# A decoder on one core: halving the last cross attention, the first group's tokens and the last group's experts, with part of the expert weighting on ScalarE

## The chip, the cores and the metric

The kernel runs on one core of a Trainium2 chip. TensorE (PE), VectorE (DVE), ScalarE (ACT), GpSimd (POOL) and SyncE (SP) each execute their own queue in order and wait for each other on semaphores. The metric is the device time of one execution in microseconds (us); the median of three runs counts.

## The reference

The input is x (128 sequences of 64 tokens, 128 features), a context of the same shape and a mask. Two layers follow each other, each of a self attention, a cross attention and a feed-forward part, with a residual and a layer norm after every part:

```
x = _layernorm(x + _L0_attn_ref(x, ...))        # 16 heads of 64, causal
x = _layernorm(x + _L0_xattn_ref(x, ctx, ...))  # 16 heads of 8
x = _layernorm(x + _L0_ffn_ref(x, ...))         # xq = clip(xn*128/gamma); y = xq @ w_q * (gamma*beta/128)
x = _layernorm(x + _L1_attn_ref(x, ...))        # scores = latent @ latent.T, rank 64
x = _layernorm(x + _L1_xattn_ref(ctx, x, ...))  # queries from the tokens, keys of ctx and tokens, RMS norm of q and k
x = _layernorm(x + _L1_ffn_ref(x, ...))         # 8 experts, top 2, y = sum_e cw[e] * (x @ We[e].T + be[e])
```

In the feed-forward part of layer 0, gamma is the maximum of |xn| over all tokens of all sequences. So nothing behind it can start before the last token has passed the first two parts.

## The kernel before

The 8192 tokens are 16 groups (G) of 512, a group four tiles of 128 tokens. `pass_a(b, a, x)` runs the first two parts as a pipeline over groups: input norm of group b, self attention of group a, cross attention of group x. `last_cross(15)` is the cross attention of the last group alone. Behind it stands the global maximum. `pass_b(f, m, n)` is the pipeline of the other four parts: feed-forward and rank-64 attention of group n, second cross attention of group m, experts of group f. It begins with group 0 alone as n, and `finish(15)` is the experts of the last group alone. At three places one group is alone: around `last_cross`, in the first call of `pass_b`, and from the end of its last call to the end of the program.

Each engine's code lists the steps in the order of its queue, so this order is fixed. A step waits with `wait_ge` on the signal of the step that it needs. PSUM has five tensors: pa, pb and pc of 1024 columns (two banks each), pd and pe of one bank.

What the change touches, by lines of the kernel before:

- The last `pass_a(None, 15, 14)`. PE projects the self attention of group 15 tile by tile into pd (`project`, L499) and signals `o_made` after the fourth tile. DVE adds the residual (`sum_x1`, L1702), makes the norm's statistics, ACT the reciprocal root (`root`, two instructions, L1152 and L1153), DVE x1 (L1653). ACT keeps the z of each tile for the projection (`keep_z`, L1110) and last of all takes a root of group 14 (`stat3`). DVE masks the context's values (`keep_vx`, L1683), POOL adds their bias (`bias_vx`, L1492).
- `last_cross` (from L595): PE transposes the four tiles of x1, ACT copies them to tx (L1221), PE makes queries of 512 columns, ACT keeps them (L1224), and then come scores, exponentials and weighted values by tiles. DVE takes the maximum of the scores and subtracts it (`shift_x`, L1781 and L1784). At its end POOL and DVE normalise y for the maximum (L1547 to L1551 and L1841 to L1847).
- `pass_b(None, None, 0)`: thirteen steps of group 0, each on 512 tokens, one after the other through one bank, pe: quantise (L1892), product (L709), sum and norm, transposition, latents, values, scores, softmax, transposition, attention, projection, sum and norm, second norm, transposition (kept by L1269), and then the queries of the second cross attention (L790).
- The end of `pass_b(14, 15, None)` and `finish` (L1040, L1445, L2119): `project_y` (L893) of four tiles into pa, sum and norm (L2112), x5, its transposition, gates (L1055), top two and their weights (L2155 to L2172), the experts' products of a tile in 1024 columns of PSUM (L1047), and `mix`, which for each tile multiplies eight experts' 128 columns by the token's weight and adds them up on DVE, one instruction for each (L2132).

## Time and profile before

| what | us |
|---|---|
| three runs | 2606.55, 2612.11, 2612.18 |
| median | 2612.11 |
| the profiled execution's own time | 2607.93 |
| its span, first to last instruction | 2606.1 |
| PE busy | 2430.5 (93%) |
| DVE busy | 1829.6 (70%) |
| ACT busy | 1354.8 (52%) |
| POOL busy | 559.5 (21%) |
| mean granted TensorE clock | 0.983 of full |

The span is cut in 40 slices in the page's second part. PE is busy for nine tenths or more in nearly all of them and at the full granted clock; the exceptions are the first slice, slices 15 and 16 (from 915 to 1040 us: the end of the first stage, the maximum and the first group of the second) and the last. The busy share of the whole span therefore says little of the three places. They are read in the list of instructions in order of time, with the window view for the clock.

### The profile page before, as it was taken

To read this page: it belongs to the slowest core of one execution; us is meant where nothing else is said; L and a number is where in the kernel's file an instruction comes from. 1 tells how busy PE (TensorE), PEld (TensorE's weight loads), DVE (VectorE), ACT (ScalarE), POOL (GpSimd) and SP (SyncE) were. 2 spreads that over 40 slices of the span, in tenths; PEclk is the share of its full clock that TensorE was granted. 3 is DMA by queue.
4 is the path that set the end of the run, shared out by engine and by line. 5 is a ranking of instruction groups with operands and counts; after the bars stand their busy time and mean duration, and the time that the engine had idled before them with its cause. 6 is when DMAs were issued, how large, how long until landed. Compare 5 with 4: busy or idle time off the path is not lost.

```text
span 2606.1 us, 74548 instructions
## 1 busy us (share of the span) xinstructions
PE 2430.5 (93%) x32626; PEld 1570.3 (60%) x32626; DVE 1829.6 (70%) x4237; ACT 1354.8 (52%) x2355; POOL 559.5 (21%) x504
## 2 busy tenths in 40 slices
PE   7999999999999985899999999999999999999996
PEld 4666666666666653466566566566565565565654
DVE  4787778888878875566676676676676676676655
ACT  3555555555555542554555555555555555555552
POOL 1232222322322322221121122122122122122010
PEclk9999999999999996999999999999999999999998
DMA  2000000000000000000000000000000000000000
GB/s 75 10 10 14 10 10 10 11 10 10 10 10 14 10 34 21 5 2 10 1 10 10 1 10 10 2 10 10 2 10 10 2 10 9 2 10 9 2 5 10
DMA packets 29268, 28.25 MB, mean 11 GB/s; under 512 B 1288, under 2 KB 26128, under 8 KB 28560
## 3 DMA queue, kind: packets, MB, share of 16 engines
q1 hardware_dynamic: 28944, 23.47, 3.0%
q8 instruction: 259, 4.24, 0.7%
q14 instruction: 65, 0.53, 0.1%
HBM read 19.27 MB, written 4.19 MB: 9 GB/s over the span
## 4 chain that ended last, share of the span: by engine, by line
PE 67%; DVE 26%; ACT 4%; issue 2%; POOL 0%; DMA 0%; SPq 0%; DVEq 0%; POOLq 0%; ACTq 0%
PE pa L839 7%; PE pb L874 5%; PE pa L893 4%; PE pc L810 4%; PE pe L934 4%; PE pc L859 3%; PE pd L885 3%; PE pd L499 3%; PE pa L432 3%; PE pc L436 2%; PE pd L822 2%; PE pb L525 2%; PE pc L471 2%; PE pa L450 2%; PE pc L790 2%; DVE st L1942 2%
## 5 line engine op out<-in xcount | busy, mean ns | idle before, releaser
L1594 POOL TENSOR_TENSOR sq<-kt 128x512 f32<-128x512 f32 x128 | 133.4, 1042 | 666.1 <-ACT kt L1312 491.9
L1501 POOL TENSOR_TENSOR va<-va,small 128x1024 f32<-128x1024 f32 x64 | 121.9, 1904 | 574.4 <-DVE small L1679 574.4
L839 PE MATMUL pa<-wts,vblk 128*128 128x512 f32 x512 | 244.2, 599 | 0.0
L1960 DVE TENSOR_TENSOR st<-pc,small 128x1024 f32<-128x1024 f32 x128 | 155.8, 1217 | 74.5 <-PE pc L859 50.9
L1333 ACT ACTIVATE st<-st,small 128x1024 f32<-128x1024 f32 x128 | 146.7, 1146 | 116.0 <-DVE st L1960 116.0
L2015 DVE SCALAR_TENSOR_TENSOR y<-pe,small,y 128x128 f32<-128x128 f32 x420 | 147.2, 351 | 75.4 <-PE pe L934 62.6
L859 PEld LDWEIGHTS pc<-qt,kt 64*64 64x64 f32 x8192 | 131.1, 134 | 73.6 <-issue 46.4
L1327 ACT ACTIVATE va<-pa 128x1024 f32<-128x1024 f32 x128 | 129.8, 1014 | 67.5 <-PE pa L839 65.5
L874 PE MATMUL pb<-va,st 128*64 128x65 f32 x4096 | 151.6, 225 | 11.9 <-DVE sq L1971 11.4
L839 PEld LDWEIGHTS pa<-wts,vblk 128*128 128x128 f32 x512 | 93.0, 190 | 113.4 <-issue 98.0
L874 PEld LDWEIGHTS pb<-va,st 128*64 128x64 f32 x4096 | 134.2, 137 | 41.3 <-issue 18.9
L1659 DVE TENSOR_SCALAR kt<-pc,wts 128x512 f32<-128x512 f32 x128 | 93.6, 739 | 89.3 <-PE pc L436 89.2
L859 PE MATMUL pc<-qt,kt 64*64 64x64 f32 x8192 | 148.7, 221 | 3.3 <-DVE st L1960 1.9
L1931 DVE TENSOR_REDUCE small<-va 128x16 f32<-128x1024 f32 x64 | 77.7, 1214 | 89.5 <-ACT va L1289 89.5
L432 PE MATMUL pa<-tT,wts 128*128 128x512 f32 x256 | 135.7, 612 | 1.3 <-DMA wts<-weights_a 1.2
L450 PE MATMUL pa<-wts,tT 128*128 128x512 f32 x256 | 126.6, 618 | 9.5 <-ACT zt L1110 9.4
L1339 ACT ACTIVATE zt<-pd 128x512 f32<-128x512 f32 x128 | 75.8, 592 | 114.1 <-PE pd L885 114.1
L810 PE MATMUL pb<-vblk,wts 128*128 128x512 f32 x256 | 133.8, 605 | 0.0
L934 PE MATMUL pe<-wts,tx 128*128 128x512 f32 x240 | 133.0, 636 | 0.0
L436 PE MATMUL pc<-tT,wts 128*128 128x512 f32 x256 | 132.2, 598 | 0.6 <-DVE kt L1659 0.6
L810 PE MATMUL pc<-vblk,wts 128*128 128x512 f32 x256 | 127.3, 606 | 5.6 <-ACT kt L1312 5.6
L499 PE MATMUL pd<-wts,zt 128*128 128x128 f32 x1024 | 129.5, 280 | 0.0
(358 smaller groups left out, 5276.7 us busy)
## 6 DMA issues: line engine op xcount, KB each, us to landing
x_in<-x SPq DMA_DIRECT2D x16, 256.0 KB, 2.9
c_in<-ctx_t SPq DMA_DIRECT2D x16, 256.0 KB, 2.7
c_in<-ctx SPq DMA_DIRECT2D x16, 256.0 KB, 3.1
out<-zx SPq DMA_DIRECT2D x15, 256.0 KB, 2.4
wts<-weights_b SPq DMA_DIRECT2D x1, 2048.0 KB
wts<-weights_a SPq DMA_DIRECT2D x1, 1032.0 KB, 7.8
wts<-weights_a SPq DMA_DIRECT2D x1, 1024.0 KB, 9.5
wts<-weights_a SPq DMA_DIRECT2D x1, 961.0 KB
```

The lines of the kernel that those rows point to most:

```text
L432: pe.matmul(pa[:, 512 * (p % 2):512 * (p % 2) + 512], w("q0", P * p, P * p + P), tT[:, :], start=True, stop=True).then_inc(q_made.sem, 1)
L436: pe.matmul(pc[:, 512 * (p % 2):512 * (p % 2) + 512], w("k0", P * p, P * p + P), tT[:, :], start=True, stop=True).then_inc(k_made.sem, 1)
L450: last = pe.matmul(pa[:, 512 * c:512 * c + 512], tT[:, t * P:(t + 1) * P], w("v0", 512 * c, 512 * c + 512), start=True, stop=True)
L499: last = pe.matmul(pd[:, t * P:t * P + P], zta[t % 2][:, p, :], w("o0", P * p, P * p + P), start=(p == 0), stop=(p == NP - 1))
L810: pe.matmul((pb, pc)[c][:, 512 * (p % 2):512 * (p % 2) + 512], w("yk", P * p, P * p + P), kvt[:, 4 * c:4 * c + 4, :], start=True, stop=Tru ...
L839: last = pe.matmul(pa[:, 512 * h:512 * h + 512], kvt[:, b, :], w("yv", 512 * h, 512 * h + 512), start=True, stop=True)
L859: last = pe.matmul(pc[S * half:S * half + S, col:col + S], kt[r, p, keys_at:keys_at + S], qt[r, p, S * b:S * b + S], start=True, stop=True)
L874: last = pe.matmul(pb[S * e:S * e + S, at:at + DH + 1], pr[:, NP * e + p, :], vy[:, b % 2, 2 * p + e, :], start=True, stop=True)
L934: pe.matmul(pe_[:, :], tx[:, t * P:(t + 1) * P], w("exp", 512 * c, 512 * c + 512), start=True, stop=True).then_inc(e_made.sem, 1)
L1333: act.activation(st[:, b % 2, :], st[:, b % 2, :], ACT.Exp, bias=mbl[:, b:b + 1]).then_inc(yp_ready.sem, 1)
L1960: dve.tensor_tensor(st[:, b % 2, :].rearrange("p (e a n) -> p e a n", e=2, n=S), pc[:, :].rearrange("p (e a n) -> p e a n", e=2, n=S), by_ ...
L2015: last = dve.scalar_tensor_tensor(y[:, t, :], made, weight, y[:, t, :], ALU.mult, ALU.add)
```

## The change

Signals of the three places count two halves (two tiles each) for the group concerned: `halved` signals have one count more from group 1 on.

- Last `pass_a`: tiles 2 and 3 of the projection go to pc. After two tiles PE signals `o_made`. Sum, root, x1, transposition, copy and queries of each half are instructions of their own. The first half's stand inside the last `pass_a`, the second half's partly behind the first scores in `last_cross`. DVE's and ACT's steps of group 14 move behind the first half's.
- In `last_cross` pa and pc change places. Tile 2 of y is normalised on DVE together with tile 3, no longer on POOL.
- `first_tokens(0)` takes the steps of group 0 out of `pass_b(None, None, 0)`. Each step is two instructions or two sets, of 256 columns; half 0 uses pb, half 1 pa, alternating between their two banks.
- End: tiles 2 and 3 of `project_y` go to pc, and sum, norm, x5, transposition, gates and weights go by halves (banks pe and pd). Tiles 0 and 2 keep `mix`. For tiles 1 and 3 ACT multiplies the eight experts' columns by their weights into st (`weigh`), and DVE adds the eight up with one reduction (`gather`).
- The loops of all calls are written out. In the other passes each engine's instructions stand in the order that they had.

DVE at the end of the last `pass_a`, before (res is the self attention's sum of group 15, resx the cross attention's of group 14, vblk the masked values, state the x2 of group 14):

```order
L1743 TENSOR_TENSOR resx<-pe,xbx 128x512
L1644 BN_STATS small<-resx 128x6 x4
L1647 BN_AGGR small<-small 128x2 x4
L1683 TENSOR_TENSOR vblk<-pb,cst 128x64x16
L1702 TENSOR_TENSOR res<-pd,xb 128x512
L1644 BN_STATS small<-res 128x6 x4
L1647 BN_AGGR small<-small 128x2 x4
L1653 TENSOR_SCALAR x<-res,small 128x128 x4
L1653 TENSOR_SCALAR state<-resx,small 128x128 x4
L1644 BN_STATS small<-state 128x6 x4
L1647 BN_AGGR fstat<-small 128x2 x4
```

The same place after, up to the start of the second half's sum (L2156 is the sum of group 14, L2069 its x2):

```order
L2127 TENSOR_TENSOR res<-pd,xb 128x256
L2129 BN_STATS small<-res 128x6 x2
L2132 BN_AGGR small<-small 128x2 x2
L2099 TENSOR_TENSOR vblk<-pb,cst 128x64x16
L2139 TENSOR_SCALAR x<-res,small 128x128 x2
L2156 TENSOR_TENSOR resx<-pe,xbx 128x512
L2060 BN_STATS small<-resx 128x6 x4
L2063 BN_AGGR small<-small 128x2 x4
L2069 TENSOR_SCALAR state<-resx,small 128x128 x4
L2060 BN_STATS small<-state 128x6 x4
L2063 BN_AGGR fstat<-small 128x2 x4
L2127 TENSOR_TENSOR res<-pc,xb 128x256
```

The first half's sum stands ahead of the masking now and its x1 right behind it; the second half's sum comes behind all of group 14.

PE at the same place, before (L389 are transpositions of x1, L660 the queries, L616 scores, L624 transpositions of the exponentials):

```order
L489 MATMUL pa<-st,va 64x64 x32
L499 MATMUL pd<-wts,zt 128x128 x16
L389 MATMUL pe<-cst,x 128x128 x4
L660 MATMUL pe<-tx,wts 128x512
L616 MATMUL pb<-sq,kq 64x256 x8
L616 MATMUL pc<-sq,kq 64x256 x8
L616 MATMUL pa<-sq,kq 64x256 x8
L624 MATMUL pb<-cst,stx 128x128 x8
```

And after:

```order
L504 MATMUL pa<-st,va 64x64 x32
L399 MATMUL pd<-cst,x 128x128 x2
L517 MATMUL pc<-wts,zt 128x128 x8
L405 MATMUL pd<-tx,wts 128x256
L517 MATMUL pc<-wts,zt 128x128 x8
L678 MATMUL pb<-sq,kq 64x256 x8
L678 MATMUL pa<-sq,kq 64x256 x8
L399 MATMUL pc<-cst,x 128x128 x2
L405 MATMUL pc<-tx,wts 128x256
L686 MATMUL pb<-cst,stx 128x128 x8
L678 MATMUL pc<-sq,kq 64x256 x8
```

The first half's transposition and queries lie between the projections of tiles 2 and 3, and the third tile's scores come behind the first tile's transposition.

ACT in `finish`, before, with the first of four pairs of roots of x6:

```order
L1448 ACTIVATE small<-small,cst 128x4
L1449 ACTIVATE small<-small 128x4
L1451 ACTIVATE tx<-pe 128x512
L1453 ACTIVATE small<-small 128x4
L1455 ACTIVATE kq<-pe 8x512
L1458 ACTIVATE small<-small,cst 128x1
L1459 ACTIVATE small<-small 128x1
```

And after (L1831 is `weigh`, pa holds tile 1's experts and pb tile 3's):

```order
L1815 ACTIVATE tx<-pe 128x256
L1591 ACTIVATE small<-small,cst 128x2
L1592 ACTIVATE small<-small 128x2
L1820 ACTIVATE small<-small 128x2
L1815 ACTIVATE tx<-pd 128x256
L1825 ACTIVATE kq<-pe 8x256
L1831 ACTIVATE st<-pa,small 128x128 x8
L1820 ACTIVATE small<-small 128x2
L1825 ACTIVATE kq<-pd 8x256
L1837 ACTIVATE small<-small,cst 128x1
L1838 ACTIVATE small<-small 128x1
L1831 ACTIVATE st<-pb,small 128x128 x8
```

Both `weigh` stand in one queue with the second half's gap and the roots: the second ahead of tile 1's root, the first ahead of the second half's gap.

The core of the diff:

```diff
 class Signal:
-        return g * self.per + (n + self.lead)
+        return g * self.per + (n + self.lead) + (self.first if g > 0 else 0)
 # PE
+            def turn_half(x, half, bank):
+                pe.wait_ge(x1_ready.sem, x1_ready.at(x, half + 1))
+                for t in (2 * half, 2 * half + 1):
+                    last = pe.transpose(bank[:, t * P:(t + 1) * P], x1[:, t, :], ident)
+                last.then_inc(x1_turned.sem, 1)
+            def queries_half(x, half, bank):
+                columns = slice(2 * P * half, 2 * P * half + 2 * P)
+                pe.wait_ge(x1t_ready.sem, x1t_ready.at(x, half + 1))
+                pe.matmul(bank[:, columns], w("xq"), tx[:, columns], start=True, stop=True).then_inc(qx_made.sem, 1)
...
+                    bank = pc if b is None and t >= 2 else pd
+                    if b is None and t == 2:
+                        pe.wait_ge(s_shifted.sem, s_shifted.at(a, TILES))
...
+                if b is None:
+                    turn_half(a, 0, pd)
+                if a is not None:
+                    project(2)
+                if b is None:
+                    queries_half(a, 0, pd)
...
+                quantised(0)
+                quantised(1)
+                turn_x3(0)
+                turn_x3(1)
+                latents_1(0)
+                latents_1(1)
+                values_1(0)
+                values_1(1)
+                turn_cn()
+                scores_1(0)
+                scores_1(1)
...
-                turn(pe_, x5, x5_turned)
...
+                gate(0, pe_)
+                experts(0, pb)
+                experts(1, pa)
+                turn_last(f, 1, pd)
+                gate(1, pd)
+                turn_cw(0, pe_)
+                expert_bias(0, pe_)
+                experts(2, pc)
+                turn_cw(1, pd)
+                expert_bias(1, pd)
+                experts(3, pb)
 # ACT, last pass_a, last_cross and finish
+                if b is None:
+                    root_half(own, a, 0)
+                    keep_half(a, 0, pd)
+                if a is not None:
+                    keep_z(3)
...
+                if b is None:
+                    queries_half(a, 0, pd)
...
+                root_half(own, x, 1)
+                keep_half(x, 1, pc)
                 exps_x(0)
+                queries_half(x, 1, pc)
                 keep_px(0)
...
+                def weigh(t, bank, slot):
+                    act.wait_ge(cw_ready.sem, cw_ready.at(f, t // 2 + 1))
+                    act.wait_ge(e_made.sem, e_made.at(f, t + 1))
+                    for e in range(E8):
+                        last = act.activation(st[:, slot, D * e:D * e + D], bank[:, D * e:D * e + D], ACT.Copy,
+                                              scale=cw[:, t, e:e + 1])
+                    last.then_inc(e_weighed.sem, 1)
 # DVE
+                if b is None:
+                    sum_half(0, pd)
+                    keep_vx()
+                    make_half(0)
+                if x is not None:
+                    sum_x2()
...
+                def gather(t, slot, count):
+                    dve.wait_ge(e_weighed.sem, count)
+                    parts = st[:, slot, :].rearrange("p (e c) -> p c e", c=D)
+                    own(dve.tensor_reduce(y[:, t, :], parts, AX.X, ALU.add))
...
+                make_x5(0)
+                sum_last(own, f, 1, pc)
+                top_gates(0, pe_)
+                make_x5(1)
+                gate_weights(0)
+                mix(0, pb, 1)
+                top_gates(1, pd)
+                sum_bias(0, pe_)
+                gate_weights(1)
+                gather(1, 0, 1)
+                add_up(0, 1)
+                mix(2, pc, 2)
+                sum_bias(1, pd)
+                apply(0)
+                apply(1)
+                add_up(2)
+                gather(3, 1, 2)
+                add_up(3)
+                apply(2)
+                apply(3)
```

## Rows read from the trace of the kernel before

**Rows 1.** Busy time of each engine by stretch; PEclk is the granted clock.

```profile
1060.00:2400.00 1340.00, 1297.29 (x15634) 813.46 (x15633) 901.21 (x2494) 735.41 (x1299) 242.24 (x252) 1.00 0.03 7
...
972.00:980.00 8.00, 3.75 (x18) 1.40 (x19) 1.97 (x12) 2.44 (x5) 5.19 (x6) 0.51 0.29 125
...
1010.00:1020.00 10.00, 3.46 (x13) 2.78 (x14) 5.91 (x26) 1.10 (x3) 1.27 (x1) 0.50 0.00 0
...
2576.00:2590.00 14.00, 12.16 (x33) 6.56 (x34) 6.66 (x35) 1.39 (x3) 0.00 (x0) 0.63 0.00 1
```

**Rows 2.** Instructions in order of time, end of first stage: start, us, engine, line.

```profile
959.94 1.97 PE L406 MATMUL pb<-wts,c_in 128*64 128x128 f32 x32
...
960.15 0.25 DVE L1679 RECIPROCAL small<-small 128x16 f32<-128x16 f32 x1
...
964.02 3.84 PE L499 MATMUL pd<-wts,zt 128*128 128x128 f32 x32
...
967.89 0.69 DVE L1702 TENSOR_TENSOR res<-pd,xb 128x512 f32<-128x512 f32 x1 [1.74 <-PE pd L499]
...
974.01 0.30 ACT L1152 ACTIVATE small<-fstat,cst 128x4 f32<-128x4 f32 x1 [3.53 <-DVE fstat L1647]
...
974.45 0.58 ACT L1221 ACTIVATE tx<-pe 128x512 f32<-128x512 f32 x1
...
980.75 1.23 DVE L1781 TENSOR_REDUCE small<-pb 128x16 f32<-128x1024 f32 x1 [6.71 <-PE pb L616]
...
992.72 1.05 ACT L1200 ACTIVATE stx<-stx 128x1024 f32<-128x1024 f32 x1
```

**Rows 3.** The same view: DVE beside POOL's addition, and without it.

```profile
906.14 3.02 DVE L1653 TENSOR_SCALAR state<-resx,small 128x128 f32<-128x128 f32 x4
906.30 2.25 POOL L1492 TENSOR_TENSOR vblk<-vblk,fold 128x1024 f32<-128x1024 f32 x1 [3.85 <-DVE vblk L1683]
...
971.54 1.11 DVE L1653 TENSOR_SCALAR state<-resx,small 128x128 f32<-128x128 f32 x4
```

**Rows 4.** The same view: pieces of 256 columns in the cross attention's end.

```profile
996.07 0.38 ACT L1212 ACTIVATE tx<-pc 128x256 f32<-128x256 f32 x1
...
997.25 0.42 DVE L1810 TENSOR_TENSOR resx<-pc,xbx 128x256 f32<-128x256 f32 x1 [2.54 <-PE pc L652]
...
998.23 0.25 DVE L1802 BATCH_NORM_AGGREGATE small<-small 128x2 f32<-128x6 f32 x2
```

**Rows 5.** The same view: the last group's y ahead of the maximum.

```profile
1004.82 0.72 POOL L1551 TENSOR_TENSOR y<-y,wts_ab 128x256 f32<-128x256 f32 x1
...
1008.16 0.17 DVE L1861 TENSOR_REDUCE small<-small 128x1 f32<-128x18 f32 x1
```

**Rows 6.** The same view: start, first product and end of group 0's steps.

```profile
1010.56 0.75 DVE L1892 TENSOR_SCALAR tT<-pe,small 128x512 f32<-128x512 f32 x1
...
1011.83 2.08 PE L709 MATMUL pe<-wq,tT 128*128 128x128 f32 x8 [2.27 <-DVE tT L1893]
...
1046.74 3.78 PE L790 MATMUL pc<-wts,kq 128*128 128x512 f32 x4 [0.87 <-ACT kq L1269]
```

**Rows 7.** The same view: the program's end; and four scaled pieces on ACT.

```profile
902.48 1.28 ACT L1093 ACTIVATE nrm<-x_in,small 128x128 f32<-128x128 f32 x4
...
2569.59 3.74 PE L893 MATMUL pa<-wts,zt 128*128 128x128 f32 x32
...
2577.15 1.12 PE L389 MATMUL pe<-cst,x_in 128*128 128x128 f32 x4 [3.82 <-DVE x_in L2151]
...
2580.86 0.19 DVE L2155 COPY small<-pd 128x32 f32<-128x32 f32 x1 [3.77 <-PE pd L1055]
...
2584.94 2.67 DVE L2132 SCALAR_TENSOR_TENSOR y<-pb,small,y 128x128 f32<-128x128 f32 x7
...
2590.68 0.69 DVE L2176 TENSOR_TENSOR resx<-pe,x_in 128x512 f32<-128x512 f32 x1 [3.08 <-PE pe L1067]
...
2603.82 0.35 DVE L2146 TENSOR_SCALAR zx<-y,small 128x128 f32<-128x128 f32 x1 [0.37 <-ACT small L1459]
```

More of the change, by code:

```diff
@@ new lines, in pass_a @@
+                if a is not None:
+                    queries_keys(7)
+                    values(0)
+                if x is not None:
+                    turn_x(0)
+                if a is not None:
+                    scores(0)
+                if x is not None:
+                    scores_x(1)
+                    attend_x(0)
+                if a is not None:
+                    values(1)
+                    context_keys()
+                if x is not None:
+                    turn_x(1)
@@ new lines, in pass_a @@
+                if a is not None:
+                    scores(1)
+                if x is not None:
+                    scores_x(2)
+                if a is not None:
+                    attend(0)
+                if x is not None:
+                    attend_x(1)
+                if a is not None:
+                    values(2)
+                if x is not None:
+                    turn_x(2)
+                if a is not None:
+                    scores(2)
+                if x is not None:
+                    scores_x(3)
@@ new lines, in pass_a @@
+                if a is not None:
+                    attend(1)
+                if x is not None:
+                    attend_x(2)
+                if a is not None:
+                    project(0)
+                    values(3)
+                if x is not None:
+                    turn_x(3)
+                if a is not None:
+                    scores(3)
+                    attend(2)
+                if x is not None:
+                    attend_x(3)
+                if a is not None:
+                    project(1)
@@ L688, in pass_b, with turn_last @@
+            def turn_last(f, half, bank):
+                pe.wait_ge(x5_ready.sem, x5_ready.at(f, half + 1))
+                for t in (2 * half, 2 * half + 1):
+                    last = pe.transpose(bank[:, t * P:(t + 1) * P], x5[:, t, :], ident)
+                last.then_inc(x5_turned.sem, 1)
             def pass_b(f, m, n):
@@ L1256, in pass_b, with x5_root @@
+            def x5_root(own, f, half):
+                some = slice(2 * half, 2 * half + 2)
+                act.wait_ge(x5_stat.sem, x5_stat.at(f, half + 1))
+                own(act.activation(lnv[:, some], mv[:, some, 1], ACT.Ln, bias=k("eps5")))
+                act.activation(rstd[:, some], lnv[:, some], ACT.Exp, scale=-0.5).then_inc(x5_rstd.sem, 1)
             def pass_b(f, m, n):
@@ L1434, in pass_b @@
+                if m is not None:
+                    keep_z(6)
+                if m is not None and n is None:
+                    x5_root(own, m, 0)
+                if m is not None:
+                    keep_z(7)
                 if n is not None:
@@ L1459, in finish @@
                     act.activation(rstd[:, t:t + 1], lnv[:, t:t + 1], ACT.Exp, scale=-0.5).then_inc(x6_rstd.sem, 1)
+                keep_x5t(0, pe_)
+                x5_root(own, f, 1)
+                gap(0)
+                keep_x5t(1, pd)
+                keep_cwt(0, pe_)
+                weigh(1, pa, 0)
+                gap(1)
+                keep_cwt(1, pd)
+                x6_root(0)
+                weigh(3, pb, 1)
+                for t in range(1, TILES):
+                    x6_root(t)
                 own.done()
@@ new lines, in sum_last @@
+            def sum_last(own, m, half, bank):
+                tiles = (2 * half, 2 * half + 1)
+                some = slice(2 * half, 2 * half + 2)
+                dve.wait_ge(yo_made.sem, yo_made.at(m, half + 1))
+                dve.wait_ge(x4b_ready.sem, x4b_ready.at(m, 1))
+                if half == 0:
+                    dve.wait_ge(x6_ready.sem, x6_ready.at(m - 1, 1))
+                made = bank[:, 2 * P * half:2 * P * half + 2 * P].rearrange("p (t c) -> p t c", c=D)
+                own(dve.tensor_tensor(resx[:, some, :], made, xbx[:, some, :], ALU.add))
+                for t in tiles:
+                    last = dve.bn_stats(stats[:, t, :], resx[:, t, :])
+                own(last)
+                for t in tiles:
+                    last = dve.bn_aggr(mv[:, t, :], stats[:, t, :])
+                last.then_inc(x5_stat.sem, 1)
@@ L2080, in pass_b @@
                     mix(5)
[L2081 removed]
+                if m is not None and n is not None:
                     sum_x4()
@@ L2124, in mix, with sum_bias @@
+                def sum_bias(half, bank):
+                    some = slice(2 * half, 2 * half + 2)
+                    dve.wait_ge(be_made.sem, be_made.at(f, half + 1))
+                    made = bank[:, 2 * P * half:2 * P * half + 2 * P].rearrange("p (t c) -> p t c", c=D)
+                    own(dve.tensor_tensor(resx[:, some, :], made, x5[:, some, :], ALU.add))
+                def mix(t, bank, count):
+                    dve.wait_ge(cw_ready.sem, cw_ready.at(f, t // 2 + 1))
                     dve.wait_ge(e_made.sem, e_made.at(f, t + 1))
```

1327 lines of the change are left out of this document (865 added, 462 removed).

## The prediction

> **What bounds the kernel now.** First I read the window view. Over the long stretch from 1060 to 2400 us PE is busy for 1297 of 1340 us at the full clock [rows 1]; what goes on there is bound by PE, and the change leaves the order there as it is. At three places PE is far from busy and its granted clock is 0.50 to 0.63, so at or near the lower level, 1.2 GHz [rows 1]. There the list of instructions in order of time shows a chain in which one engine works and the others wait.
>
> The end of the first stage: the last projection ends at 967.9, and the first scores' maximum starts on DVE at 980.75, 12.9 us later [rows 2]. In this chain ACT's copy of the transposed x1 starts only at 974.45, behind two roots of group 14 that wait for DVE [rows 2]. Group 0's tokens: 36.2 us from 1010.56 to 1046.74, one step at a time [rows 6]. The end: from the last projection, about 2573.3, to the last norm, 2604.2, 30.8 us [rows 7].
>
> **Lengths of the pieces.** A DVE addition from PSUM takes 0.69 for 512 columns [rows 2] and 0.42 for 256 [rows 4]. So halving an instruction costs 0.15 us more for the pair, and sum with statistics of a half takes 1.23 (997.25 to 998.48) [rows 4]. An ACT copy of 256 takes 0.38 [rows 4], two roots about 0.5 (0.44 between the starts of the first root and of the copy behind them [rows 2]). At the lower clock four tiles' product takes 2.08 [rows 6], which I halve to 1.04 and add 0.15; a pair of transpositions is half of 1.12 and as much again, 0.7 [rows 7]. At the full clock I take 0.4.
>
> **First place.** Half 0 needs only the second projection, and PE is past it when the context's product starts at 959.94 [rows 2]; DVE is free of its softmax at 960.4 [rows 2], so sum and statistics end at 961.6. The context's product ends at 961.9 [rows 2]; masking, 1024 columns as the maximum's 1.23 [rows 2], takes about 1.2, to 963.15. Now POOL starts its addition of 2.2 us on the masked values, and DVE's x1 runs beside it. In an earlier pass the same pair stands: four such instructions beside it take 3.02 instead of 1.11 [rows 3], one of them waiting for POOL's end. The bounds are 0.6 and 2.5; I take 2.5, since the row has the same two instructions in the same sequence. x1 of half 0 is there at 965.6. The Trainium skill's GPSIMD Engine Reference, section Key points, says that POOL shares its SBUF interfaces with DVE and that they contend when DVE runs in a two-port mode or has two SBUF inputs; the trace agrees with 3.02 against 1.11. By that rule group 0's x3 beside POOL's residual would pay too, which no row shows; by the row alone the sum below would be 0.5 us less.
>
> Transposition to 966.05, copy to 966.5, and behind the copy on ACT the z of the last tile (1024 columns, about 1.05 like the exponential's [rows 2]), which waits some 2.4 us more than before; PE covers that with the third projection until 967.8 and the queries (0.6). The fourth projection ends at 970.0, 2.1 later than before. ACT has half 0's queries by 969.15, so the first scores stand at 971.1. DVE does group 14's sum and x2 until 970.5, half 1's sum until 971.75, ACT the root, DVE x1 until 973.0 (0.65 beside POOL, whose instructions of one input delay it little). The maximum starts at 973.1, 7.65 earlier than 980.75.
>
> Part of that is given back. The third tile's scores need half 1's queries, and ACT keeps these behind the first exponential: maximum and subtraction (2 x 1.23) end at 975.55, the exponential takes 1.05, the queries twice 0.38, so 977.4. Then scores at 1.1 (full clock) or 2.0 (lower; the kernel before had 0.51 from 972 to 980 [rows 1]). The last exponential, 992.72 before [rows 2], stands at 985.5 or 986.4: 7.2 or 6.3 earlier. I take 6.8.
>
> y of the maximum: POOL's second half ends at 1005.54 and DVE went on to 1008.16 behind a third tile of POOL's [rows 5]. Now four DVE instructions of 256 columns at 0.42 to 0.47 follow 1005.54, to 1007.4: 0.7 more. First place: 7.5.
>
> **Second place,** from quantising (0). DVE quantises both halves by 1.6; PE has the first product at 2.0, the second at 2.9. DVE is the slower one: two sums and statistics until 4.5, two x3 until 6.2 (0.5 of it beside POOL). Transposed copies at 6.3 and 7.3. PE then has latents, values, context and scores of both halves back to back: the scores end at 12.2 and 13.3. Two shifts (0.9 each) and exponentials, then DVE's two softmaxes (1.1 each) until 16.4. Transposition, attention and projection: the first half passes while the second is a step behind; the projections are done at 19.8 and 20.8. DVE sums to 22.4, makes x4 with new statistics (1.45 each) to 25.3, the second norm to 26.5. The first half's copy ends at 27.1, and the queries, which need only it at first, start there: 9.0 less than 36.2 [rows 6]. All PE steps stand at the lower clock here, as in the trace [rows 1]; if it rises in the dense part from 6 to 13, 0.9 more.
>
> **Third place.** The first two projections now feed DVE at 2566.75, and x5 of half 0 is there at 2570.3. Its transposition on PE and ACT's root cost nothing: the last z goes by in the time that PE spends on the third projection, pulled ahead of it. The fourth ends as before, about 2573.4. The gates start there at once, and experts of tiles 0 and 1 follow. In the trace PE waited 3.82 for x_in, and its transpositions took 1.12 [rows 7]; now it has no such gap, and I count full clock until 2577.7. Top two and weights of four tiles take DVE 3.1 before (from 2580.86 to 2583.9, 1.0 ahead of the 2.67 row [rows 7]); they are some twenty small instructions of which only eight are by tile, so I count 2.65 for two tiles, 1.5 and 1.15. DVE: sum of half 1 to 2574.7, first half's top two, x5 of half 1 to 2576.85, weights, `mix` of tile 0 from 2578.05 (before 2584.55, ahead of the 2.67 row [rows 7]) to 2581.1. Then comes what was not between the tiles before: second half's top two, bias (0.42), weights, to 2584.2. It takes the place of DVE's wait of 3.08 and the bias sum of 0.69 [rows 7].
>
> `weigh` on ACT is eight pieces; four take 1.28 [rows 7], so eight about 2.4. The first ends at 2582.6. `gather` reads 1024 elements per partition in strides; the nearest row is the reduction of 1024 at 1.23 [rows 2], bounds 0.7 and 2.5, since no row has the stride. So tile 1 takes DVE 1.6 with its addition in place of the 2.67 and one more such instruction, and with statistics both tiles are done at 2586.75. `mix` of tile 2 to 2589.85. Tile 3's experts need the second half's weights and end at 2587.7 (full) or 2589.4 (lower clock); the second `weigh` ends at 2590.2 or 2591.9, and tile 1's root waits behind it, and so does DVE with apply. The end comes at 2595.2 or 2596.75 instead of 2604.17 [rows 7]: 9.0 or 7.4. I take 8.2.
>
> **Sum.** 7.5 + 9.0 + 8.2 = 24.7. The profiled execution took 2607.93, which gives 2583.2. It lies 4.2 below the median of the runs, two of which are at 2612 and one at 2606.6; I add 0.8 and forecast 2584.
>
> **Rivals.**
> - *The halves don't overlap.* If each step passes both halves on together, each split pair costs 0.15. Some 30 of them in group 0's chain give +4.5 there, the first place keeps 2 (ACT's copy no longer behind group 14), the third keeps 3 by `weigh`: 2607. For it speaks that the second place alternates two engines with one of them often the slower; against it that each half has a count of its own on each signal and that DVE's piece lasts as long as PE's. The Trainium skill's VectorE: DVE Perf Modes, section The TRN2 errata, speaks for it: it says that each instruction pays a fixed part and advises pieces of 512 elements or more. The rows agree on a fixed part, 0.15, but the idle time it competes with is larger. Chance 0.05.
> - *The lower clock reaches the experts.* Then tiles 0 and 1 end at 2581.3, half 1's gates and so all behind them come 3.6 later: third place 4.6, first 6.7, together 20.3: 2588. Against it: by the working above PE has no gap over 0.3 us from the third projection to 2577. Chance 0.13.
> - *POOL holds nothing up and the clock rises early.* First place 9, second 9.9, third 9.0: 2580. Chance 0.07.
> - *Slower: another rhythm of the middle passes.* They start 16 us earlier but with POOL and DVE in another relation. A fourfold DVE instruction beside POOL's addition costs 1.9 more [rows 3]. If two more of them in each of the 14 full passes came to stand so, with PE waiting, that is 53 us: 2637. It decides from 24.7 / 14 = 1.8 us a pass on, so from one such pair in each, since PE has only 3% idle there [rows 1]. Against it: each engine's order there is the same, and PE, not DVE, sets the pace. Chance 0.05.
>
> My forecast has 0.70, with a range of its own from 2578 to 2591. For 8 in 10 I take 2576 to 2594, which holds the third rival and the second, a stride in `gather` twice as dear, and the 5 us between the runs.
>
> This kernel can be told from no change at about 0.3%, 8 us. Faster by more: 0.91 (the forecast, the second and third rival, and a part of the first); within: 0.05; slower: 0.04.
>
> **What would show it.** The maximum's row in `last_cross` at 973; x1 of half 0 at 2.5 us for two instructions beside POOL; group 0's queries 27 us behind its quantising; PE at the full clock in tiles 0 and 1's experts, `mix` of tile 0 about 4.7 us behind the last projection; eight pieces of `weigh` in 2.4 and `gather` in 1.2. I am wrong if the passes between 1060 and 2560 change by more than a few us, or if one of the three places gains less than 4.

## The result, and the profile after

| | before | after |
|---|---|---|
| median of the runs, us | 2610.45 (4 runs, 2606.55 to 2612.18) | 2580.51 (4 runs, 2578.66 to 2580.89) |
| the profiled execution's span | 2606.1 | 2578.8 |

The ratio is 0.9888, with a 95% interval from 0.9872 to 0.9904: 1.1% faster. The forecast was 2584, with a range from 2576 to 2594. It was counted from a median of 2612.11; a fourth run of the kernel before has since moved that to 2610.45.

The 27.3 us between the two spans are split at six starts or ends that both programs have: the start of the context's product (the last L406 before, L421 after), of the quantising of group 0, of its queries and of the last group's first projection, the end of the last projection, and the last norm's end.

| stretch, us | before | after | difference | forecast |
|---|---|---|---|---|
| start to the context's product | 959.94 | 958.54 | -1.40 | 0 |
| to the quantising: first place | 50.62 | 42.56 | -8.06 | -7.5 |
| to the queries: second place | 36.18 | 25.17 | -11.01 | -9.0 |
| to the last group's projection: the passes between | 1516.27 | 1516.46 | +0.19 | 0 |
| to the end of the last projection | 10.32 | 10.37 | +0.05 | 0 |
| to the end of the last norm: third place | 30.84 | 23.74 | -7.10 | -8.2 |

The instructions after, in order of time, first at the first place (columns as in [rows 2]):

```profile
958.54 1.97 PE L421 MATMUL pb<-wts,c_in 128*64 128x128 f32 x32
...
961.69 2.50 DVE L2139 TENSOR_SCALAR x<-res,small 128x128 f32<-128x128 f32 x2
961.86 2.25 POOL L1884 TENSOR_TENSOR vblk<-vblk,fold 128x1024 f32<-128x1024 f32 x1 [0.88 <-DVE vblk L2099]
...
971.43 1.19 DVE L2255 TENSOR_REDUCE small<-pb 128x16 f32<-128x1024 f32 x1
...
977.64 1.23 DVE L2255 TENSOR_REDUCE small<-pc 128x16 f32<-128x1024 f32 x1 [1.38 <-PE pc L678]
...
984.21 1.05 ACT L1477 ACTIVATE stx<-stx 128x1024 f32<-128x1024 f32 x1
...
998.69 0.17 DVE L2338 TENSOR_REDUCE small<-small 128x1 f32<-128x18 f32 x1
```

The maximum starts 12.9 us behind the context's product, against 20.8 [rows 2]. x1 of half 0 costs 2.50 beside POOL, as in [rows 3]. The third maximum waits 1.38 us for scores, and the last exponential is 7.1 earlier than before.

The second place, the same view:

```profile
1001.10 0.48 DVE L2383 TENSOR_SCALAR tT<-pe,small 128x256 f32<-128x256 f32 x1
...
1005.60 1.78 DVE L2368 TENSOR_SCALAR x<-res,small 128x128 f32<-128x128 f32 x4
...
1008.97 1.06 PE L777 MATMUL pa<-tT,wts 128*64 128x256 f32 x2
...
1010.83 0.61 PE L783 MATMUL pa<-wts,tT 128*128 128x128 f32 x4
...
1018.36 1.06 PE L821 MATMUL pb<-wts,kq 128*128 128x128 f32 x4
...
1024.30 1.28 DVE L2368 TENSOR_SCALAR nrm<-kq,small 128x128 f32<-128x128 f32 x4
...
1026.27 3.78 PE L961 MATMUL pc<-wts,kq 128*128 128x512 f32 x4
```

Four products of 128x128 take 0.61 at 1010.83 and, at the lower level, 1.06 at 1018.36: in this execution the clock rose in the dense part and fell again before the projection. The window view of after, for the middle and for places two and three:

```profile
1040.00:2380.00 1340.00, 1297.81 (x15636) 813.54 (x15634) 901.49 (x2494) 735.45 (x1299) 242.04 (x252) 1.00 0.03 7
1001.00:1010.00 9.00, 5.32 (x17) 3.10 (x17) 7.42 (x31) 2.65 (x9) 1.45 (x2) 0.50 0.00 1
...
1010.00:1013.00 3.00, 3.00 (x21) 2.55 (x21) 0.64 (x3) 1.92 (x4) 0.00 (x0) 0.89 0.30 87
1013.00:1020.00 7.00, 4.34 (x24) 3.77 (x23) 3.67 (x12) 2.55 (x6) 0.00 (x0) 0.82 0.00 0
...
2557.00:2563.00 6.00, 4.81 (x16) 1.89 (x14) 5.34 (x27) 2.96 (x11) 0.00 (x0) 0.78 0.01 3
2563.00:2570.00 7.00, 5.52 (x10) 2.19 (x10) 6.54 (x19) 1.32 (x5) 0.00 (x0) 0.50 0.00 0
```

In the middle every engine is busy for the same time as in [rows 1], within 0.6 us. The end, in order of time:

```profile
2551.05 2.05 PE L1069 MATMUL pc<-wts,zt 128*128 128x128 f32 x16 [0.47 <-ACT zt L1677]
...
2555.10 1.88 PE L1292 MATMUL pa<-wts,tx 128*128 128x512 f32 x4
...
2557.33 0.35 DVE L2798 TENSOR_SCALAR y<-pb,small 128x128 f32<-128x128 f32 x1
...
2558.84 2.09 ACT L1831 ACTIVATE st<-pa,small 128x128 f32<-128x128 f32 x8
...
2559.62 3.13 PE L1292 MATMUL pc<-wts,tx 128*128 128x512 f32 x4
...
2563.33 1.87 DVE L2809 TENSOR_REDUCE y<-st 128x128 f32<-128x1024 f32 x1
...
2565.67 3.78 PE L1292 MATMUL pb<-wts,tx 128*128 128x512 f32 x4
...
2569.55 2.18 ACT L1831 ACTIVATE st<-pb,small 128x128 f32<-128x128 f32 x8 [2.58 <-PE pb L1292]
...
2572.18 0.35 DVE L2824 TENSOR_SCALAR zx<-y,small 128x128 f32<-128x128 f32 x1 [1.93 <-ACT small L1838]
...
2573.18 1.84 DVE L2809 TENSOR_REDUCE y<-st 128x128 f32<-128x1024 f32 x1
...
2576.49 0.35 DVE L2824 TENSOR_SCALAR zx<-y,small 128x128 f32<-128x128 f32 x1 [0.37 <-ACT small L1838]
```

Tile 3's experts stand behind the second half's weights on PE and run at the lower clock (3.78 for what takes tile 1's 1.88 at the full level), so `weigh` of tile 3 is late, tile 1's root stands behind it on ACT, and DVE waits 1.93 for that root. The reduction in `gather` takes 1.87 and 1.84.

### The profile page after: what moved, and what is told of

Its sections match the earlier page's. It is cut to its first block, busy times and chain, and to the rows that moved or that the text cites. A ratio compares the mean times of both kernels' runs of the same rounds, so it can differ in the third digit from the quotient of the medians.

```text
span 2578.8 us, 74627 instructions
## 1 busy us (share of the span) xinstructions
PE 2427.6 (94%) x32631; PEld 1567.1 (61%) x32631; DVE 1835.2 (71%) x4249; ACT 1364.0 (53%) x2394; POOL 557.7 (22%) x503
## 4 chain that ended last, share of the span: by engine, by line
PE 67%; DVE 26%; ACT 4%; issue 2%; POOL 0%; DMA 0%; SPq 0%; DVEq 0%; POOLq 0%; ACTq 0%
PE pa L1012 7%; PE pb L1047 5%; PE pa L1069 4%; PE pc L983 4%; PE pe L1110 4%; PE pc L1032 3%; PE pd L1058 3%; PE pa L447 3%; PE pd L517 3%; PE pc L451 2%; PE pd L995 2%; PE pb L543 2%; PE pc L486 2%; PE pa L465 2%; PE pc L961 2%; DVE st L2545 2%
## 5 line engine op out<-in xcount | busy, mean ns | idle before, releaser
L1665 ACT ACTIVATE va<-pa 128x1024 f32<-128x1024 f32 x128 | 129.8, 1014 | 67.8 <-PE pa L1012 65.6
```

## The experiments

Stretches of each run as in the table above, from the profiled execution, and the times of the runs:

| run | to the quantising | to the queries | end | median, us (range) | ratio to before |
|---|---|---|---|---|---|
| after | 42.56 | 25.17 | 23.74 | 2580.51 | 0.9888 |
| e8_same | 42.76 | 26.22 | 23.74 | 2581.05 (2579.97 to 2585.47) | 0.9899, 0.9882 to 0.9915 |
| e1_in_step | 42.33 | 38.85 | 21.73 | 2591.94 (2591.69 to 2593.13) | 0.9940, 0.9923 to 0.9956 |
| e2_x1_first | 41.01 | 26.25 | 23.73 | 2580.37, one run | |
| e3_experts_first | 42.32 | 26.81 | 21.73 | 2580.38, one run | |
| e4_flat_gather | 42.90 | 26.30 | 23.10 | 2580.49, one run | |
| e5_all_mix | 42.95 | 26.33 | 24.10 | 2582.94, one run | |
| e6_queries_first | 47.14 | 26.66 | 22.56 | 2584.89, one run | |
| e11_queries_again | 47.38 | 26.42 | 22.58 | 2580.73 (2579.71 to 2583.93) | 0.9887, 0.9870 to 0.9904 |
| e7_together | 40.94 | 26.19 | 20.41 | 2577.18 (2575.17 to 2579.15) | 0.9880, 0.9864 to 0.9897 |
| e10_busy | 41.87 | 22.77 | 20.41 | 2571.50 (2571.23 to 2571.95) | 0.9853, 0.9837 to 0.9870 |
| e12_busy_cross | 39.95 | 22.77 | 20.42 | 2571.09 (2570.39 to 2572.95) | 0.9854, 0.9837 to 0.9872 |
| e13_only_busy | 42.11 | 22.77 | 21.73 | 2574.93 (2574.64 to 2575.62) | 0.9869, 0.9852 to 0.9885 |

**e1_in_step: is it the overlap of the halves?** In `first_tokens` all waits on PE, ACT, POOL and DVE (except within one DVE step) like

```diff
-                    pe.wait_ge(x3_ready.sem, x3_ready.at(n, half + 1))
+                    pe.wait_ge(x3_ready.sem, x3_ready.at(n, 2))
```

> The changed kernel, but in group 0's steps every wait for a half waits for both halves; banks, instructions and their order stay. From the quantising to the queries the changed kernel took 25.2 us, the kernel before 36.2. Theory (the gain is one half's PE step lying beside the other half's DVE or ACT step): the stretch is 35 to 40 us, the program 10 to 15 us longer than the changed kernel. Rival (the gain is that separate banks or shorter pieces save waiting by themselves): 25 to 28 us.

Measured 38.85, from the first to the second of these lines of its list in order of time; the third shows the clock at its end:

```profile
1000.37 0.48 DVE L2383 TENSOR_SCALAR tT<-pe,small 128x256 f32<-128x256 f32 x1
...
1039.22 3.78 PE L961 MATMUL pc<-wts,kq 128*128 128x512 f32 x4 [0.65 <-ACT kq L1546]
...
2578.08 1.98 PE L1292 MATMUL pb<-wts,tx 128*128 128x512 f32 x4
```

The separate banks and halves alone cost 2.7 against the 36.18 of before; the gain is the overlap. Against the 25.2 to 26.8 of the profiles that have these steps unchanged it makes 12.0 to 13.7, with what the clock adds where PE's steps lie dense. The runs' median grew by 11.4 only, mainly because tile 3's experts ran at the full clock here, 1.98, and the end took 21.73 with no edit there.

**e2_x1_first: what does POOL hold up?**

```diff
                     sum_half(0, pd)
+                    make_half(0)
                     keep_vx()
-                    make_half(0)
```

> The changed kernel, but DVE makes x1 of half 0 ahead of masking the context's values, so that it doesn't lie beside POOL's addition. In the changed kernel x1 took 2.50 us and the maximum's start in the last cross attention was 12.9 us behind the start of the context's product. Theory (POOL holds up the normalisation, which reads SBUF alone, and not the addition that reads PSUM and comes beside it now): x1 0.6, the addition of group 14 0.7, the maximum 11.5 us behind the context's product. Rival (POOL holds up whatever DVE does beside it): the addition takes 2 us or more, and the maximum comes 12.5 us behind it or later.

```profile
960.82 0.64 DVE L2139 TENSOR_SCALAR x<-res,small 128x128 f32<-128x128 f32 x2 [0.60 <-ACT small L1320]
...
962.52 0.68 DVE L2156 TENSOR_TENSOR resx<-pe,xbx 128x512 f32<-128x512 f32 x1
962.67 2.23 POOL L1884 TENSOR_TENSOR vblk<-vblk,fold 128x1024 f32<-128x1024 f32 x1 [1.55 <-DVE vblk L2099]
...
969.82 1.19 DVE L2255 TENSOR_REDUCE small<-pb 128x16 f32<-128x1024 f32 x1
...
973.41 1.97 PE L686 MATMUL pb<-cst,stx 128*128 128x128 f32 x8 [1.87 <-ACT stx L1477]
```

The theory holds: x1 0.64, the addition that reads PSUM 0.68 beside POOL, the maximum 11.1 behind the context's product instead of 12.9. At the quantising 1.55 of these 1.8 are left, 41.01 against 42.56; the other profiles with this place unchanged have 42.3 to 43.0. PE's first transposition took 1.97 here, at the lower clock, against 1.09 in the first profile of the changed kernel, but the unaltered program has 1.97 there too in e8, so the edit needn't be the reason. The Trainium skill's SBUF — State Buffer, section Who interferes with whom, says that a DVE instruction with at most one SBUF input outside the two-port modes doesn't contend with GpSimd; the trace agrees, 0.68.

**e3_experts_first: the order at the end.**

```diff
                 experts(2, pc)
+                experts(3, pb)
                 turn_cw(1, pd)
                 expert_bias(1, pd)
-                experts(3, pb)
 # ACT
                 x6_root(0)
+                x6_root(1)
                 weigh(3, pb, 1)
-                for t in range(1, TILES):
+                for t in range(2, TILES):
```

> The changed kernel, but in the end PE computes tile 3's experts ahead of the transposition and bias of the second half's weights, and ACT takes tile 1's root ahead of weighing tile 3. In the changed kernel the last norm ended 23.7 us behind the last projection, and DVE waited 1.9 us for tile 1's root. Theory (the order in PE's and ACT's queues made tile 3 late): experts of tile 3 start 2.9 earlier and the stretch is 21.6. Rival (DVE's own chain or the later bias sets the end): 23.2 or more, the second half's bias addition waiting 1 us or more.

21.73, as the theory said, and DVE no longer waits for a root. But e1 had 21.73 with the old order, since the clock was full at tile 3's experts there, and in e3 it was full too. So this run doesn't tell the order from the clock. Three later kernels with this order help: in e7, e10 and e12 tile 3's experts took 2.69, 2.07 and 2.25, DVE didn't wait for a root, and the end was 20.4 each time. So far the end doesn't depend on the clock with this order; no profile of it had these experts wholly at the lower level (3.78).

**e4_flat_gather: the price of the stride.**

```diff
+                    spread = st[:, slot, :].rearrange("p (c e) -> p e c", e=E8)
-                        last = act.activation(st[:, slot, D * e:D * e + D], bank[:, D * e:D * e + D], ACT.Copy,
+                        last = act.activation(spread[:, e, :], bank[:, D * e:D * e + D], ACT.Copy,
 # gather
-                    parts = st[:, slot, :].rearrange("p (e c) -> p c e", c=D)
+                    parts = st[:, slot, :].rearrange("p (c e) -> p c e", e=E8)
```

> The changed kernel, but ACT writes the weighted experts with the expert innermost, so that DVE's reduction of eight reads neighbours and ACT writes in strides. The reduction took 1.87 and 1.84 us, a reduction of 1024 to 16 sums takes 1.23, eight weighted pieces took 2.09 and 2.18. Theory (the stride in reading costs): the reduction 1.2 to 1.3, ACT's eight 2.1, tile 2's experts are mixed 0.6 earlier. Rival (128 sums cost more than 16, whatever the layout): 1.8 again. Second rival (the stride costs on the writing side as well): the reduction 1.2, ACT's eight 2.7 or more.

```profile
2559.39 2.22 ACT L1832 ACTIVATE st<-pa,small 128x128 f32<-128x128 f32 x8
...
2563.89 1.21 DVE L2810 TENSOR_REDUCE y<-st 128x128 f32<-128x1024 f32 x1
```

The first theory: the stride cost DVE 0.66 for 1024 elements, the number of sums nothing; on ACT it costs 0.13 for eight pieces. The Trainium skill's Vector Engine (DVE) Microarchitecture Reference, section Measured stream behaviour on trn2, says for another operation, of two inputs, that hopping at every element costs about 0.65 of a cycle per element at 0.96 GHz; an estimate from that is 0.69 for 1024, and the trace agrees with 0.66.

**e5_all_mix: what `weigh` is worth.** The two `weigh` are left out, and DVE runs `mix(1, pa, 2)` and `mix(3, pb, 4)` in place of the two `gather`.

> The changed kernel, but DVE mixes the experts of all four tiles and ACT weighs none. From the last projection's end to the last norm's end the changed kernel took 23.7 us when tile 3's experts ran at the lower clock (DVE waited 1.9 us for tile 1's root) and 21.7 in another run, with the same end, when they ran at the full clock and DVE didn't wait. Theory (a mix costs DVE 3.05 where the reduction costs 1.85, and DVE never waits): 24.1 to 24.4 at either clock, so the weighting on ACT is worth 0.6 at the lower clock and 2.4 at the full one. Rival (without the weighting the tiles follow each other as in the kernel before): 26 or more.

24.10, as expected: a mix costs 1.2 more than the strided reduction, twice, but DVE doesn't wait. So the weighting on ACT gave 0.4 where the clock was low (23.74). Where it was full (21.73) it gave 2.4 if the four mixes end at 24.10 there too, which no run shows: tile 3's experts took 3.78 in e5.

**e6_queries_first and e11_queries_again.**

```diff
+                queries_half(x, 1, pc)
                 exps_x(0)
-                queries_half(x, 1, pc)
 # PE
+                scores_x(2)
                 turn_x(0)
-                scores_x(2)
```

> The changed kernel, but in the last cross attention ACT keeps the second half's queries ahead of the first exponential, and PE makes the third tile's scores ahead of the first tile's transposition. In the changed kernel the last exponential started 25.7 us behind the context's product (25.4 to 25.9 in three runs with the same first stage), DVE idle 1.4 us ahead of the third maximum. Theory (the queries' place in ACT's queue delays the third tile): no idle time there, 24.2 to 24.6. Rival (the delayed transposition of the first tile makes the fourth tile's scores late instead): 25.5 or more, with the idle time ahead of the fourth maximum.

Windows of e6:

```profile
971.00:979.00 8.00, 3.45 (x30) 2.06 (x31) 7.65 (x10) 4.52 (x7) 7.84 (x10) 1.00 0.55 229
980.00:990.00 10.00, 10.00 (x127) 8.71 (x124) 4.01 (x8) 3.87 (x4) 2.72 (x3) 0.52 0.01 2
990.00:1000.00 10.00, 7.04 (x51) 5.43 (x49) 5.75 (x26) 4.01 (x14) 1.19 (x2) 0.50 0.18 41
```

The third maximum started at 976.56 without idle time, as the theory said, and the fourth waited 1.79 for its scores, as the rival said. What decided in this profile was neither: the clock stayed full until about 980, while the changed kernel has its lower stretch from about 976.5 to 980 and the full level after it (its transpositions take 1.94 at 978.17 and 1.09 at 982.16). In e6 the level was low from 980 on, where PE is busy for all of the 10 us. The last exponential came 27.15 behind the context's product, the quantising 4.6 later than in the changed kernel. The edit was run again:

> The kernel with the second half's queries ahead of the first exponential once more. In its first run the third maximum followed without idle time, but the granted clock was at the lower level from 980 to 1010 and the quantising started 47.1 us behind the context's product instead of 42.6; the program took 2584.9. Theory (the order of the queries makes PE's work sparse enough just where the clock falls, so that it stays low): 46 to 48 again, the runs' median at 2583 to 2586. Rival (the long stretch at the lower clock was that one execution's): 41 to 42, the median at or below the changed kernel's 2580.5 to 2581.

The profiled execution had the same long stretch, 47.38. But it is the longest of the four runs, 2583.93, and the others took 2579.71 to 2581.00. So the long stretch came in both profiles and probably not in every execution; how often is open.

**e8_same.**

> The changed kernel once more, unaltered. Theory (the moment at which TensorE's granted clock changes differs from execution to execution, and with it the sizes of the second and third place): group 0's steps 25.2 to 27 us, the end 21.7 to 23.8, the program 2578 to 2583. Rival (a kernel's stretches repeat to 0.2 us, and the differences so far came from the edits): 25.2 and 23.7 again.

Second place 26.22 instead of 25.17 for the same program: the clock rose a little later in group 0's steps and fell before the transposition behind the softmax. The other runs with these steps unchanged took 26.2 to 26.8. The end was 23.74 again. So of the second place's 11.0 about one us was that execution's. The longest of these four runs, 2585.47, has no profile.

**e7_together.** The edits of e2, e3 and e4 in one kernel.

> The changed kernel with three edits: x1 of half 0 ahead of the masking; tile 3's experts ahead of the second half's weights' transposition and tile 1's root ahead of the weighing; the weighted experts written with the expert innermost. Theory (each takes away a part of the chain): the quantising starts 41.0 behind the context's product instead of 42.6, the end is 20.4 to 20.8 instead of 21.7 to 23.7, the program 2 to 4 us shorter than the changed kernel in the same rounds. Rival (PE comes to the same work earlier, at the lower clock, and gives it back): within 1 us of the changed kernel.

40.94, 20.41 and 2577.18: all three as the theory said, 3.9 below e8, measured together with it, whose lowest run (2579.97) is above this kernel's highest (2579.15).

**e10_busy and e13_only_busy: is it the clock?** On top of e7, or of the changed kernel alone:

```diff
+            def keep_busy(n):
+                for _ in range(n):
+                    pe.matmul(pc[:, 0:128], ident, ident, start=True, stop=True)
...
+                keep_busy(24)
                 pe.wait_ge(peak_local.sem, 1)
...
+                keep_busy(6)
                 quantised(0)
                 quantised(1)
+                keep_busy(8)
                 turn_x3(0)
...
                 scores_1(1)
+                keep_busy(7)
...
                 project_1(1)
+                keep_busy(18)
                 turn_ln(0)
```

> The kernel with the three edits (x1 first, experts first, expert innermost), and PE fills its waits with products of the identity matrix into a free bank that nobody reads: 24 ahead of the maximum's product, 6 ahead of the quantised product, 8, 7 and 18 at three waits of group 0's steps. With the three edits alone: 41.0 us to the quantising, 26.2 from there to the queries, the program 2577.2. Theory (what PE executes decides the granted clock, and the lower level lengthens about ten pieces of PE on group 0's chain by some 0.4 each): the clock stays at the full level, the steps take 22 to 23, the program 2572 to 2574. Rival (the clock doesn't follow this filling): the steps take 26 or more, since filling that runs at the lower level delays what stands behind it. Second rival (DVE bounds the chain, not PE's clock): full clock, but 25 or more.

> The changed kernel with PE's waits filled as in the filled kernel, but without the three edits. Changed kernel: 42.6 to the quantising, 25.2 to 26.2 from there to the queries, the end 23.7. Theory (the clock alone shortens group 0's steps): 22.8 for the steps, the program 2575 to 2577. Rival (filling helps only together with the three edits): 25 or more, 2579 or more.

The windows of e10, and then of e7:

```profile
998.00:1003.00 5.00, 4.33 (x35) 3.76 (x33) 4.57 (x19) 0.61 (x3) 0.00 (x0) 1.00 0.01 3
1003.00:1010.00 7.00, 5.63 (x32) 3.67 (x33) 4.72 (x19) 3.85 (x12) 1.45 (x2) 1.00 0.13 39
1010.00:1017.00 7.00, 6.07 (x48) 5.31 (x48) 4.41 (x16) 2.92 (x8) 0.00 (x0) 1.00 0.00 0
1017.00:1024.00 7.00, 5.98 (x35) 4.17 (x34) 3.95 (x20) 3.05 (x9) 2.13 (x4) 1.00 0.00 0
```

```profile
998.00:1003.00 5.00, 2.52 (x10) 1.93 (x9) 3.65 (x14) 0.04 (x1) 0.00 (x0) 0.50 0.00 0
1003.00:1010.00 7.00, 4.90 (x16) 2.98 (x17) 4.83 (x21) 3.37 (x11) 1.46 (x2) 0.50 0.03 6
```

The rivals of both runs are dead: with work that nobody needs in PE's waits the granted clock is 1.00 throughout group 0's steps, and they take 22.77, in all three kernels with the filling. The stretches at the lower level thus cost 3.4 of the 26.2. e10's median is 5.7 below e7's and e13's 6.1 below e8's, each measured on another chip, where the kernel before took 2611.0 and 2609.0 against 2608.7 beside e7 and e8. Not all of that is group 0's steps. In the profiles they give 3.4 and 3.5, and the passes behind them another 1.2 and 1.1, as the second cross attention's queries start at the full clock (1.99 for what took 3.78 in the changed kernel). e10 came 1.6 earlier to the context's product, where nothing was changed, and lost 0.9 at the first place: with the clock at 0.50 from 971 to 977 its last exponential came 0.65 later, and the 24 filling products were still running when the maximum's product had its input, so that this starts 0.87 behind it (0.06 in e13). e13 has 2.0 from its end, where nothing is filled either:

```profile
2561.22 1.98 PE L1301 MATMUL pb<-wts,tx 128*128 128x512 f32 x4
```

Tile 3's experts ran at the full level there, as in e1; whether the filling has a part in that is open. The times spread over 0.7 and 1.0 us in e10 and e13, over 2.6 in e12, over 5.5 in e8 and over 2.2 in the first runs of the changed kernel.

**e12_busy_cross.** e10 with e6's edit, the fourth tile's scores ahead of the second's transposition on PE, and `keep_busy` of 3, 1, 4 and 4 in the last cross attention.

> The filled kernel, and in the last cross attention ACT keeps the second half's queries ahead of the first exponential, PE makes the third tile's scores ahead of the first tile's transposition and the fourth's ahead of the second's, and fills its waits there with 12 products of the identity matrix. The filled kernel had the lower clock from 971 to 977 and took 41.9 us from the context's product to the quantising, its last exponential 24.6 behind that product. Theory (the queries' place costs 1.4, and what made the earlier order lose was only the clock that fell): full clock, the last exponential at 21 to 22, the quantising at 38 to 39.5, the program 2568 to 2570. Rival (the clock falls all the same while PE waits for DVE's maxima): 41 to 47, the program 2571 or more.

The granted clock was 1.00 up to 986 us and 0.72 from there to 992. The last exponential came 23.43 behind the context's product, 1.2 earlier than in e10, so the order of e6 does gain where the clock holds; but that is 1.4 beyond the 22 expected at most. The quantising at 39.95 is half a us beyond its 39.5, and the program, expected at 2568 to 2570, is e10's within its interval. The next limit is ACT's own queue:

```profile
977.70 1.22 DVE L2273 TENSOR_TENSOR stx<-pb,small 128x1024 f32<-128x1024 f32 x1
...
980.08 1.02 ACT L1496 ACTIVATE zt<-pc 128x1024 f32<-128x1024 f32 x1 [1.18 <-PE pc L690]
981.00 1.05 ACT L1490 ACTIVATE stx<-stx 128x1024 f32<-128x1024 f32 x1
```

The fourth tile's scores are ready for the exponential at 978.9, and it starts at 981.0, behind the copy of the third tile's probabilities.

## Why the prediction was right, and where its sizes were off

The mechanism was right at all three places, and no rival's story took its place. It is shown by a run at the second place alone (e1). At the first and the third place no run separates the halving from the new order of the steps; there the account rests on rows that came near where the forecast had them. The sizes were off in both directions and in part cancelled. Step by step:

- **The passes between**: +0.19. The rival in which POOL and DVE fall into another rhythm is dead; nothing of its 53 us came.
- **First place**, -8.06 against -7.5. The maximum came 7.92 earlier (forecast 7.65), the last exponential 7.1 (6.8), the end of y gave 0.95 (0.7). x1 beside POOL cost 2.50, the price taken from [rows 3]; e2 shows that it is paid for the place in DVE's queue alone, and that an instruction which reads PSUM pays nothing.
- **Second place**, -11.01 against -9.0. The overlap was right (e1). The mis-sized term is the lower clock, which the sum counted at all PE steps: in the dense part it rose, here from about 1010.5 to 1017.5, which the third rival had priced at 0.9. What it made can't be read off exactly, since no profile has the lower level all through. With the clock full only from about 1011.5 to 1015, e8 took 26.22; with a rise at 1014 e3 took 26.81; the forecast with no rise was 27.1. The working itself was short ahead of the scores and long behind them: in e3, at the lower level up to there, the first half's scores ended 13.0 behind the quantising (forecast 12.2), and from the end of all scores to the queries e8, at the lower level from 1015 on, took 13.2 (forecast 13.8). The 0.5 for x3 beside POOL's residual, which no row of before showed, was right: x3 took 1.78 where the second norm's same four pieces took 1.28 without POOL.
- **Third place**, -7.10 against -8.2, which was the middle between 9.0 (full clock) and 7.4 (lower clock). The clock was low, so 7.4 was the case to compare. Tile 0's mix started 7.0 earlier against the last projection's end, forecast 6.5. Too cheap was `gather`: 1.87 and 1.84 where the contiguous reduction's 1.23 was taken, inside the bounds of 0.7 and 2.5; e4 shows that this was the stride. `weigh` was cheaper than its 2.4: 2.09 and 2.18.
- **Rival: the halves don't overlap.** e1 built it: +2.7 instead of the +4.5 worked out, where the changed kernel's profiles have -9.4 to -11.0.
- **Rival: the lower clock reaches the experts.** It didn't reach tiles 0 and 1 (1.96 and 1.88) but tiles 2 and 3, where the sum already had it as its lower case.
- **Rival: POOL holds nothing up and the clock rises early.** Its 2580 is the number nearest to the measured 2580.51, but its story isn't what happened: POOL held x1 up to 2.50, and the third place ended at the lower clock. Only the early clock at the second place came.
- **What no step had**: the program came 1.40 earlier to the first place. The first and the third projection of the program, of before and of after:

```profile
10.47 2.05 PE L432 MATMUL pa<-tT,wts 128*128 128x512 f32 x2 [1.16 <-DMA wts<-weights_a]
...
14.02 1.91 PE L432 MATMUL pa<-tT,wts 128*128 128x512 f32 x2
```

```profile
9.90 2.07 PE L447 MATMUL pa<-tT,wts 128*128 128x512 f32 x2 [0.69 <-ACT tT L1371]
...
13.48 1.27 PE L447 MATMUL pa<-tT,wts 128*128 128x512 f32 x2
```

  Before, PE waits for weights there and has the lower clock for longer; its instructions are the same. Among the twelve later runs the context's product started between 956.91 and 958.91 us, and e4, at 957.56, waited 1.10 for the weights too; why this one profile of before has 959.94 stays open. These terms together make 2.6 us: 1.4 here, 2.0 and 0.6 at the second and first place, less 1.1 at the third and 0.2 between the second and the third. The sum had given 2583.2 for the profiled execution; it was 2580.58, 0.1 from the median, so that the 0.8 added for the median was not needed.

## What to carry to other kernels

Where a program has one group alone and each engine works while the others wait, halves with counts of their own can take away a good quarter of the stretch (36.2 to between 25.2 and 26.8 here), and a run with the halves tied together shows whether it was that. Such stretches had TensorE at its lower clock for much of the time here; price each step at both levels, and look at what the last waiting engine has queued in front of it, since an order that is right at the full clock can wait at the lower one. One profile is one execution: a term of one us on TensorE's pace is read from two.

## What the hardware showed unexpectedly

- An edit that takes away a wait can lose where the clock moves with it: e6 took away 1.4 us of idle time and had the quantising 4.6 later in its profile, where the lower stretch came while PE was dense. It came in both profiles of this edit, but the median of e11's runs is no longer than e8's.
- Products that nobody reads, in PE's waits, held the clock at the full level for all of group 0's steps, 22.77 instead of 26.2. The fastest kernels here are e12 and e10 with them and with the three edits of e7, 2571.1 and 2571.5, about 9 us below the change itself.
- A reduction over eight elements that lie 512 bytes apart takes 1.87 instead of 1.21 for 1024 elements on DVE, and writing at steps of 32 bytes costs ACT 0.13 in 2.09.
